# Sturm bisection in pairs of rows from wide coefficients, and an attention join in three parts with one root for two graphs

## What was changed

In the Sturm counts, d + lambda and the products that carry two rows at once are first written out for a whole window (`coefficients`); then each pair of rows takes one product of 2 x 2 terms and one sum in each direction, the two directions as chains of their own that alternate, the rescaling of every eighth row too. The sign changes are counted with two comparisons for all pairs and a tree of sums, in place of a strided reduction. In attention the join is three parts at units 4, 5 and 6, where it was one at unit 5; ScalarE takes the root of two graphs in one instruction, at unit 10 of every second graph, where it took one for each graph at unit 7; the norms of both are finished at units 12 and 13; the copies of the next graph's projections move one unit later.

```diff
+        def coefficients(e, lp):
+            HALF_W = WIN // 2
...
+            for c in range(2):
+                e.tensor_copy(COEF[:, :, 0, 0, sides[c]], spread(turned[1][c], 0))
+                d_ = turned[0][c].rearrange("p (m o) -> p m o", o=2).unsqueeze(3).to_broadcast([P, HALF_W, 2, TS])
+                ins_ = e.tensor_tensor(COEF[:, :, 1, :, sides[c]], d_, over, ALU.add)
+            lp(ins_)
+            e.tensor_tensor(COEF[:, :, 0, 1, :], COEF[:, :, 1, 1, :], COEF[:, :, 0, 0, :], ALU.mult)
+            lp(e.tensor_tensor(COEF[:, :, 1, 1, :], COEF[:, :, 1, 1, :], COEF[:, :, 1, 0, :], ALU.mult))
+            for c in range(2):
+                ins_ = e.tensor_tensor(COEF[:, :, 1, 1, sides[c]], COEF[:, :, 1, 1, sides[c]], spread(turned[1][c], 1), ALU.add)
+            lp(ins_)
+
+        def changes(e, lp):
+            n = WIN // 2
+            lp(e.tensor_scalar(SIDE, LINES[:, 1:WIN + 2:2, :], 0.0, None, ALU.is_ge))
+            e.tensor_copy(LINES[:, 0:1, :], LINES[:, WIN:WIN + 1, :])
+            for k in range(2):
+                ins_ = e.scalar_tensor_tensor(out=CHG[k], in0=LINES[:, 2:WIN + 2:2, :], scalar=0.0, in1=SIDE[:, k:n + k, :],
+                                              op0=ALU.is_ge, op1=ALU.not_equal)
+            lp(ins_)
+            e.tensor_copy(LINES[:, 1:2, :], LINES[:, WIN + 1:WIN + 2, :])
+            lp(e.tensor_tensor(CHG[0], CHG[0], CHG[1], ALU.add))
+            while n > 1:
+                n //= 2
+                lp(e.tensor_tensor(CHG[0][:, 0:n, :], CHG[0][:, 0:n, :], CHG[0][:, n:2 * n, :], ALU.add))
+            lp(e.tensor_tensor(ct, ct, CHG[0][:, 0, :], ALU.add))
...
-                for r in range(WIN):
-                    i = WIN - 1 - r
-                    for c, d_ in enumerate((dwin[:, r:r + 1], dwin1[:, i:i + 1])):
...
-                        lp.post(e.scalar_tensor_tensor(out=tm[:, c, :], in0=lam, scalar=d_, in1=LINES[:, r + 1, c, :],
-                                                       op0=ALU.add, op1=ALU.mult))
-                    for c, e_ in enumerate((ewin[:, r:r + 1], ewin1[:, i:i + 1])):
-                        lp.reached(lp.n - 1)
-                        lp.post(e.scalar_tensor_tensor(out=LINES[:, r + 2, c, :], in0=LINES[:, r, c, :], scalar=e_,
-                                                       in1=tm[:, c, :], op0=ALU.mult, op1=ALU.add))
...
+                coefficients(e, lp)
+                for m in range(WIN // 2):
+                    for c in range(2):
+                        now, then, term, big, top = side(2 * m, c)
+                        if m or c:
+                            lp.reached(lp.n - 1)
+                        lp.post(e.tensor_tensor(term, COEF[:, m, :, :, sides[c]], then.unsqueeze(2).to_broadcast([P, 2, 2, TS]), ALU.mult))
+                    for c in range(2):
+                        now, then, term, big, top = side(2 * m, c)
+                        lp.reached(lp.n - 1)
+                        lp.post(e.tensor_tensor(now, term[:, 0], term[:, 1], ALU.add))
+                    if (2 * m + 2) % BODY == 0:
+                        for c in range(2):
+                            now, then, term, big, top = side(2 * m, c)
+                            lp.reached(lp.n - 1)
+                            lp.post(e.scalar_tensor_tensor(out=big, in0=now, scalar=-1.0, in1=now, op0=ALU.mult, op1=ALU.max))
...
+                changes(e, lp)
...
+            def roots(b):
+                e.wait_ge(f_ve, b + 2)
+                e.activation(lve[:, :, 1, :], lve[:, :, 0, :], ACT.Sqrt).then_inc(f_sq, 2)
...
-                    if n == 7 and not first:
-                        norm_scalar(e, f_ve, f_sq, b - 1, 0)
-                    if n == 6 and not last:
+                    if n == 10 and u == 0 and not first:
+                        roots(b - 2)
+                    if n == 7 and not last:
                         x_copy(b + 1)
-                    if n == 8 and not last:
+                    if n == 9 and not last:
                         q_copy(b + 1, 1 - u)
-                    if n == 10 and not last:
+                    if n == 11 and not last:
                         k_copy(b + 1, 1 - u)
...
+                    if n == 4 and not first:
+                        divide(b - 1, 1 - u)
                     if n == 5 and not first:
                         join(b - 1, 1 - u)
-                    if n == 9 and not first:
-                        leave(b - 1, 1 - u)
-                    if n == 13 and not last:
+                    if n == 6 and not first:
+                        moments(b - 1, 1 - u)
+                    if n == 12 and u == 0 and not first:
+                        leave(b - 2, 0)
+                    if n == 13 and u == 0 and not first:
+                        leave(b - 1, 1)
+                    if n == 14 and not last:
                         v_copy(b + 1, 1 - u)
```

More of the change, by code:

```diff
@@ L1000, in program @@
         TS = T * SHIFTS
-        LINES = arena[:, 0:(WIN + 2) * 2 * TS].rearrange("p (r c s) -> p r c s", c=2, s=TS)
-        CHG = arena[:, 3 * SLOT:3 * SLOT + WIN * 2 * TS].rearrange("p (r c s) -> p r c s", c=2, s=TS)
-        SIDE = arena[:, 5 * SLOT:5 * SLOT + (WIN + 1) * 2 * TS].rearrange("p (r c s) -> p r c s", c=2, s=TS)
+        LINES = arena[:, 0:(WIN + 2) * 2 * TS].rearrange("p (r q) -> p r q", q=2 * TS)
+        COEF = arena[:, 3 * SLOT:3 * SLOT + 4 * WIN * TS * 2 // 2].rearrange("p (m k o q) -> p m k o q", k=2, o=2, q=2 * TS)
@@ L1004, in program @@
+        SIDE = arena[:, 8 * SLOT + 1024:8 * SLOT + 1024 + (WIN // 2 + 1) * 2 * TS].rearrange("p (r q) -> p r q", q=2 * TS)
+        CHG = [x[:, :, :].rearrange("p t n -> p (t n)")[:, 0:WIN // 2 * 2 * TS].rearrange("p (r q) -> p r q", q=2 * TS)
+               for x in (adjT, eye)]
         bi = arena[:, 8 * SLOT:8 * SLOT + 2 * WIN + 16 * TS]
         dwin1, ewin1 = bi[:, 0:WIN], bi[:, WIN:2 * WIN]
-        tm, mg, ct, cw = (bi[:, 2 * WIN + k * 2 * TS:2 * WIN + (k + 1) * 2 * TS].rearrange("p (c s) -> p c s", c=2)
-                          for k in range(4))
@@ L1008, in program, with spread @@
-        ab = bi[:, 2 * WIN + 8 * TS:2 * WIN + 12 * TS].rearrange("p (r c s) -> p r c s", r=2, c=2)
+        mg, ct, tm = (bi[:, 2 * WIN + k * 2 * TS:2 * WIN + (k + 1) * 2 * TS] for k in range(3))
+        ab = bi[:, 2 * WIN + 8 * TS:2 * WIN + 12 * TS].rearrange("p (r q) -> p r q", r=2)
+        terms = arena[:, 7 * SLOT:7 * SLOT + 8 * TS].rearrange("p (k o q) -> p k o q", k=2, o=2)
         en = bi[:, 2 * WIN + 12 * TS:2 * WIN + 16 * TS].rearrange("p (k s) -> p k s", s=TS)
-        def sturm_vector(e):
[L1016 to L1019, removed]
+        def coefficients(e, lp):
+            HALF_W = WIN // 2
+            lam = nlam[:, :, :].rearrange("p t s -> p (t s)")
+            over = lam.unsqueeze(1).unsqueeze(1).to_broadcast([P, HALF_W, 2, TS])
+            turned = (dwin, dwin1[:, ::-1]), (ewin, ewin1[:, ::-1])
+            def spread(row, o):
+                return row[:, o::2].unsqueeze(2).to_broadcast([P, HALF_W, TS])
+            for c in range(2):
[8 more added lines that the diff above has]
+            lp(ins_)
@@ L1020, in sturm_vector, with side @@
+        sides = [slice(c * TS, (c + 1) * TS) for c in range(2)]
+        def side(r, c):
+            at = sides[c]
+            return (LINES[:, r + 2:r + 4, at], LINES[:, r:r + 2, at], terms[:, :, :, at], ab[:, :, at], mg[:, at])
+        def sturm_vector(e):
+            lp = Steps(e, q_p)
+            e.memset(LINES[:, 0, :], 0.0)
+            e.memset(LINES[:, 1, :], 1.0)
+            lp(e.memset(ct, 0.0))
+            e.sem_clear(q_p)
             with e.Fori(0, N // 2 // WIN) as jj:
@@ L1026, in sturm_vector @@
                 lp(e.tensor_copy(ewin1, e2n[:, bass.ds(b0 + 1, WIN)]))
-                for r in range(WIN):
-                    i = WIN - 1 - r
-                    for c, d_ in enumerate((dwin[:, r:r + 1], dwin1[:, i:i + 1])):
-                        if r or c:
+                coefficients(e, lp)
[3 more added lines that the diff above has]
+                        if m or c:
                             lp.reached(lp.n - 1)
-                        lp.post(e.scalar_tensor_tensor(out=tm[:, c, :], in0=lam, scalar=d_, in1=LINES[:, r + 1, c, :],
-                                                       op0=ALU.add, op1=ALU.mult))
-                    for c, e_ in enumerate((ewin[:, r:r + 1], ewin1[:, i:i + 1])):
+                        lp.post(e.tensor_tensor(term, COEF[:, m, :, :, sides[c]], then.unsqueeze(2).to_broadcast([P, 2, 2, TS]), ALU.mult))
+                    for c in range(2):
+                        now, then, term, big, top = side(2 * m, c)
@@ L1036, in sturm_vector @@
                         lp.reached(lp.n - 1)
-                        lp.post(e.scalar_tensor_tensor(out=LINES[:, r + 2, c, :], in0=LINES[:, r, c, :], scalar=e_,
-                                                       in1=tm[:, c, :], op0=ALU.mult, op1=ALU.add))
[L1039 to L1053, removed]
```

(52 more changed lines are left out.)

## What the kernel has to compute

```python
def _L2_gnn_ref(features, A, W1, b1, W2, b2):
    ...
    _, U = jnp.linalg.eigh(L_norm)
    agg = jnp.einsum('mn,bnd->bmd', U.T, features)
    h = jax.nn.relu(agg @ W1 + b1)
    out = h @ W2 + b2
    return jnp.einsum('nm,bmd->bnd', U, out)

def _L3_gnn_ref(h, W, adj):
    ...
    mask = jnp.where(adj == 0, -jnp.inf, 0.0)
    scores = jnp.einsum('bhid,bhjd->bhij', q, k) / np.sqrt(HEAD_DIM) + mask
    attn = jax.nn.softmax(scores, axis=-1)
    out = jnp.einsum('bhij,bhjd->bhid', attn, v)
    ...
x = _layernorm(x + _L2_gnn_ref(...), axis=-1)
x = _layernorm(x + _L3_gnn_ref(x, L3_gnn_W, adj), axis=-1)
```

## Baseline

| | before |
|---|---|
| median of three runs | 4876.49 us (4872.52 to 4882.77) |
| the profiled execution, its own time | 4874.1 us |
| its span | 4871.9 us |
| PE busy | 3810.9 us (78%) |
| DVE busy | 3226.9 us (66%) |
| ACT busy | 1267.9 us (26%) |
| POOL busy | 1296.9 us (27%) |

### One profiled run, no edit

How to read it: one execution, slowest core, us unless ns; L and a number is a source line. 1 busy time by engine, 2 the same in 40 slices (tenths; PEclk the granted TensorE clock), 3 DMA queues, 4 the chain that set the end, 5 groups by cost and what they waited for, 6 DMA issues and landing times. The chain is left out here.

```text
span 4871.9 us, 89987 instructions
## 1 busy us (share of the span) xinstructions
PE 3810.9 (78%) x27514; PEld 2547.0 (52%) x27514; DVE 3226.9 (66%) x13802; ACT 1267.9 (26%) x4340; POOL 1296.9 (27%) x5439
## 2 busy tenths in 40 slices
PE   6549999999999999999999998999100006778887
PEld 2248888877777666666664444444000004445554
DVE  3555555555555555567778999999999982236665
ACT  1212222222222232333332212222000000117776
POOL 0025555556566666663331000000000000000000
PEclk8769999999999999999999999999555558999999
DMA  1000000000000000000000000000000000000000
GB/s 37 25 21 2 2 2 2 2 2 2 2 2 2 2 1 2 2 2 1 1 1 1 1 0 0 1 1 1 0 0 0 0 8 0 3 2 8 9 9 12
DMA packets 29966, 20.66 MB, mean 4 GB/s; under 512 B 2673, under 2 KB 28785, under 8 KB 29553
## 3 DMA queue, kind: packets, MB, share of 16 engines
q1 hardware_dynamic: 29552, 15.80, 1.1%
HBM read 11.61 MB, written 4.19 MB: 3 GB/s over the span
## 5 line engine op out<-in xcount | busy, mean ns | idle before, releaser
L314 PE MATMUL bank<-below,ones 128*128 128x320 f32 (+2 forms) x1274 | 517.7, 488 | 0.0
L203 PEld LDWEIGHTS bank<-QX,v_col 128*128 128x128 f32 x2550 | 323.4, 189 | 311.6 <-DVE QX L504 293.3
L908 PE MATMUL bank<-junk,fm 128*128 128x512 f32 x1024 | 460.3, 592 | 0.0
L1937 PE MATMUL bank<-stats,ones 128*128 128x1 f32 x2 | 0.6, 347 | 565.4 <-DVE stats L1265 565.4
L203 PE MATMUL bank<-PW 128*128 128x128 f32 (+13 forms) x2978 | 437.3, 281 | 1.2 <-DVE PW L534 0.4
L203 PE MATMUL bank<-QX,v_col 128*128 128x128 f32 x2550 | 413.1, 292 | 20.3 <-ACT v_col L289 5.4
L203 PEld LDWEIGHTS bank<-PW 128*128 128x128 f32 x2978 | 381.6, 190 | 48.8 <-DVE PW L534 44.4
L203 PE MATMUL bank<-sc,ones 128*128 128x128 f32 x1532 | 333.1, 299 | 34.6 <-ACT arena L276 24.0
L331 PE MATMUL bank<-X,arena 128*2 128x128 f32 x7392 | 320.4, 274 | 21.1 <-DVE X L551 8.0
L478 DVE RECIPROCAL sc<-bank 128x1 f32<-128x1 f32 x383 | 64.5, 169 | 395.0 <-PE bank L203 395.0
L908 PEld LDWEIGHTS bank<-junk,fm 128*128 128x128 f32 x1024 | 194.6, 190 | 244.9 <-issue 244.9
(11 more groups left out here) (475 smaller groups left out, 8902.5 us busy)
## 6 DMA issues: line engine op xcount, KB each, us to landing
xs<-in_x SPq DMA_DIRECT2D x32, 256.0 KB, 2.9
out_dram<-arena SPq DMA_DIRECT2D x16, 256.0 KB, 2.3
adj<-in_adj SPq DMA_DIRECT2D x1, 1024.0 KB, 5.7
junk<-in_level_masks SPq DMA_DIRECT2D x1, 896.0 KB, 4.5
arena<-in_L_gnn_alpha_train SPq DMA_DIRECT2D x1, 256.0 KB, 2.6
arena<-in_L_gnn_b SPq DMA_DIRECT2D x4, 64.0 KB, 5.3
arena<-in_L_gnn_W SPq DMA_DIRECT2D x1, 192.0 KB, 2.3
w1raw<-in_L_gnn_W SPq DMA_DIRECT2D x1, 128.0 KB, 5.0
```

What stands on the lines that cost most here:

```text
L203: return e.matmul(o, weights, m, **kw)
L314: e.matmul(bank[7][:, 0:width], ones[:, :], below[:, 0, 0:width], start=True, stop=True)
L908: mm = e.matmul(bank[4 + k][:, :], hN[:, k, t, :], BT[:, t, :], start=False, stop=(t == T - 1))
L1937: e.matmul(bc[:, 0:1], ones[:, :], stats[:, 0:1], start=True, stop=True).then_inc(s_lm, 1)
```

## Forecast, written ahead of the run

VectorE was taken to bound the stretch from tridiagonal form to eigenvectors. Bisection 69 us (64 in passes two and three, 5 in the first) plus attention 14 made 83 us off: 4793 us, 8 times in 10 between 4755 and 4835.

## Timing with the edit

Faster: a run takes 2.3% less time than it did.

| | before | after |
|---|---|---|
| median, us | 4876.2 (4872.5 to 4882.8, 4 runs) | 4766.8 (4762.8 to 4773.3, 4 runs) |
| the profiled execution / its span, us | 4874.1 / 4871.9 | 4773.3 / 4771.4 |
| DVE busy, us | 3226.9 | 3088.5 |
| PE busy, us | 3810.9 | 3835.7 |
| start of the bisection's first window, us | 2621.4 | 2619.9 |

The ratio is 0.9773, 95% interval 0.9760 to 0.9785: 109 us off. The stretch up to L1314 is 129.0 us shorter, the stretch behind it up to the first score is 5.3 us longer (388.3 against 383.0; it had no edit, the other kernels of the new bisection took 384.3 to 388.8, and the kernel before with shorter windows 386.3), and attention is 23.2 us longer. The profiled execution was the slowest of the four, so its attention is a few us above a typical one.

The account below looks back on a forecast made before the run.

Parts of the forecast that it names:

- VectorE sets the end of the bisection stage: Between tridiagonal form and eigenvectors VectorE sets the end; TensorE (PE) idles 565.4 us for it at L1937.
- The first pass gains only what TensorE leaves, about 5 us: First bisection pass: its counts go through TensorE, free just 5.7 us before they are ready, so about 5 us gained.
- Coefficients, 12.5 us a window: Bisection window: writing out about 9,200 coefficient elements per partition adds 12.5 us.
- The saving of 8 us net in each window: Bisection window: rows 17.5 us less, rescaling 0.5 less, counting about 2.5 less, coefficients 12.5 more; net 8 us, 32 a pass.
- Two rows: Sturm chain on VectorE: the pair form takes 0.76 us for two rows against 1.32, 17.5 us less a window.
- A rescaling: Sturm chain on VectorE: rescaling in two chains stays near 1.4 us, from 1.49; 0.5 us less a window.
- The counting: Sign changes in a window: the 7,132 ns reduction and neighbours become a tree with wide instructions, about 2.5 us less.
- The way to a slower kernel that was named: Wide chained instructions don't overlap, two rows cost about 1.05 us, windows gain nothing, attention loses 20: about 4895 us; slower 0.03.
- theory 2: For 32-row windows in the kernel before: the stop stays 3.19 us a turn, 21 turns give 67 us, about 4930 us.
- passes two and three: Second and third bisection passes: at 32 us saved a pass, they give 64 us together.
- Attention, 14 us less: Attention: fewer table loads and the split join save perhaps 35 us, late copies cost 20, final outputs 1; 14 us off.
- splitting the join in three would take away TensorE's wait for VectorE: Attention's join: TensorE waits 23.1 us for VectorE's block; split join and half the loads together take away perhaps 35 us.

## Review

### Why the prediction was right in its total, and wrong in several of its terms

**The main cause.** The gain of 109 us is the new bisection, on VectorE's path to the eigenvectors. With the attention edits undone the kernel took 4749.2 us beside 4872.8 before: 123.6 us from the bisection alone. The attention edits gave back 12 to 18 us of it.

**VectorE sets the end of the bisection stage: right.** TensorE still idles 443.7 us for it after the change, and VectorE's last result there came 129.0 us earlier.

**The first pass gains only what TensorE leaves, about 5 us: right.** It gained 6.3 us, and VectorE then stood 50.5 us for the transposes. With one group less of the second layer ahead of them the kernel took 4720.6 us where the changed one had 4766.8, and the wait fell to 1.4 us.

**Coefficients, 12.5 us a window: right in the price** (12.7), but not by its working. It counted 9,200 elements per partition; the eight instructions of a window write 12,288 (four of 2,048 and four of 1,024). At the rates it named, 1,221 ns for 1,024 and 2,292 for 2,048, 9,200 elements come to 10 to 11 us. The true size came out by luck.

**The saving of 8 us net in each window: mis-sized,** and with what the next paragraph tells this is the largest error. It measured 12.0 within a window. Two rows had been put at 0.76 us and took 0.68, which is 2.5 us a window. A rescaling had been put at 0.06 us less and took 0.38 us less (2.6 us a window). VectorE had stood idle ahead of each step of the single chain (3.3 us over 96 rescalings at each of the four steps), and with two alternating chains it shows no idle there; two reciprocals of 32 elements together take 0.48 us from start to next start, where one of 64 took 0.59. The counting gave 1.7 in place of 2.5. The way to a slower kernel that was named, wide instructions that don't overlap and two rows at about 1.05 us, did not come: the starts are 0.68 us apart.

**What the sum left out.** VectorE's stop of 3.2 us at each turn of the window loop fell to 0.6 us: about 23 us over the nine turns, some 15 of them in the passes that count. It stood in the profile, put down to issue, and the sum had no term for it. The loop's 297 computing instructions a window became 216. With windows of half the length the kernel before also fell to 0.75 us a turn, and of its 56 instruction packets on q14 three were left; the changed kernel has 5. So with a shorter body of the loop the stop and the packets became less together. That the packets make the stop is a reading: no run took them apart. No run shows the 19 us in theory 2's sum of 4930 us either, which were for twelve windows more: from the first window to L1265 the kernel with short windows took 1363.2 us against 1367.1, with 13.0 us less of stops, which leaves about 9 us for them. With the shorter stop, and a shorter way from the second pass to the third (7.7 us from last sum to first copy before, 4.7 after), passes two and three gave 118 us where 64 were forecast.

**Attention, 14 us less: wrong in sign.** It was 23 us longer in the profile, 12 to 18 us by the timed runs. The step that failed first is that splitting the join in three would take away TensorE's wait for VectorE: 23.1 us before, 24.5 after. Before, TensorE had waited while VectorE did the whole join in one block. Now the division stands one unit earlier, ahead of TensorE's transposes, and VectorE waits for those, 53.3 us in all where it had been 2.6. In one graph it stood 3.3 us and divided at 4548.74; its next extreme came at 4549.35, and TensorE, 1.47 us idle for it, went on at 4550.09. The same wait had only moved. The other waits came near the forecast. The paired root brought the waits for the exponentials from 37.6 to 14.5 us. The late copies were to make TensorE wait twice a graph, 0.8 us each, which over 15 or 16 graphs is 24 to 26 us and not the 20 that were put down; it waited 0.74 and 0.54 us, 20.4 in all.

The second step that failed was a silent one: that a wait costs its own length. TensorE's idle time in attention was the same before and after, 70 us; its 3889 matmuls took 454 us instead of 430, and its granted clock (what the chip let it run at) averaged 0.89 instead of 0.93 of full speed. In the clock's own record, where only full speed and half of it stand (39 entries of each in the changed kernel), it was at half for 74 us of attention before and 117 us after, and 69 and 107 us of this were busy. Counting work at half speed as taking twice as long, I estimate that the clock makes 19 of the 23 us more of matmul time; the rest is open. This is how a fall looks in the changed kernel, in steps of 2.5 us (PE, PEld, DVE, ACT and POOL busy in us, then the clock, the third number from the end):

```profile
4547.80:4550.30 2.50, 1.03 (x10) 0.80 (x10) 1.56 (x4) 1.43 (x4) 0.00 (x0) 1.00 0.00 0
4550.30:4552.80 2.50, 2.50 (x12) 1.55 (x10) 2.35 (x9) 1.11 (x4) 0.61 (x1) 0.70 0.00 0
4552.80:4555.30 2.50, 2.50 (x37) 1.81 (x36) 2.44 (x11) 1.59 (x5) 0.00 (x0) 0.61 0.00 0
4555.30:4557.80 2.50, 2.23 (x14) 1.16 (x12) 0.84 (x3) 0.67 (x2) 0.00 (x0) 1.00 0.00 0
```

TensorE is busy 1.03 of 2.5 us ahead of the next scores, and works at half speed in part of the next two steps, which are full. In the kernel before a short fall came once a graph (its mean is 0.94 graph after graph). In the changed one the falls were hardly more in number, 20 against 18, but many lasted longer: 15 of the 18 took 3.4 us, and of the 20 twelve took 3.4, five 6.8 and three 8.5 to 17.1 us.

**Which edit did it.** The copies one unit later. Beside the new bisection the edits of attention can be put in one after the other, each kernel as a ratio to the kernel before. With attention as before it is 0.9749. With the root paired and its outputs finished in twos it is 0.9750. With the join split as well it is 0.9728, 11 us less. With the copies a unit later as well, which is the changed kernel, it is 0.9773, 22 us more. These add up to the 12 us that attention lost. Each ratio is known to about 0.0016, 8 us, so the 22 us are clear of noise and the 11 are at its edge. In the profiles a third of what the late copies cost was idle and the rest longer matmul time. The paired root took TensorE's idle time from 70.2 to 55.7 us and brought nothing in time, because the matmuls then took 445.6 us in place of 430.9, at a mean clock of 0.88 in place of 0.92. It did gain something beside the late copies: with one root a graph, and all else as changed, the kernel took 4786.6 us, 20 more, but there the table loads also stood ahead of the late copy of the features, and TensorE waited 32.9 us for that in place of 11.8. Why the late copies and the block lower the clock more than their waits let expect wasn't settled: that would need the clock's falls placed against every pause.

So the total of 4793 against 4767 owes something to luck: the bisection's terms were 55 us short and the attention term 26 to 32 us too kind, and the two errors have opposite signs.

### What to carry to other kernels

When one engine's chain gets faster, ask at each handover who arrives first from then on; one constant (two groups ahead in place of three) was worth 42 to 46 us here. Ask after a small wait that the profile puts down to issue at each turn of a loop: here instruction packets came with it, some five a window, and a shorter loop body took both down, the stop from 3.2 to 0.75 us and the packets from 56 to 3. Moving work earlier on an engine helps only if its input is there by then: the division a unit earlier just made VectorE wait for TensorE, 53.3 us in all where it had been 2.6. Where TensorE's clock rises and falls, price a change of schedule in matmul time as well as in waits, and try moves that look neutral, such as a copy one unit later, by themselves.

### What the runs showed of the hardware that was not expected

- The comparison with zero over 4160 adjacent elements took 2326 ns before; over every other row, 33 rows or 2112 elements, it takes 2353 ns (L1036): twice the time for each element, so halving its elements gained nothing. That the gaps between the rows, or their odd number, are the cause is an inference; no run took it apart.
- Alternating chains on VectorE start an instruction of 128 elements about 0.2 us and one of 64 about 0.14 us after the one ahead, though they last 0.28 and 0.22 us. The 32-element form with a per-partition scalar had started every 0.16 us, so four times the elements cost hardly more.
- The 3889 matmuls of attention kept TensorE busy for 430 to 454 us in six kernels: 430 to 431 us where 69 to 72 us of it ran at half speed, 446 to 454 where 100 to 107 us did. Idle times of 56 to 85 us don't rank the kernels in the same order: the kernel with the least idle, 56 us, had 446 us of matmuls.
